# Filler products in three norms, B columns in two column tiles, and a new order of scan units in an eight-core Mamba tower

**Profile.** How to read it: one execution, slowest core, us unless ns; L and a number is a source line. 1 busy time by engine, 2 the same in 40 slices (tenths; PEclk the granted TensorE clock), 3 DMA queues, 4 the chain that set the end, 5 groups by cost and what they waited for, 6 DMA issues and landing times.

```text
span 125.1 us, 2543 instructions; the slowest of 8 cores (121.7 to 125.1 us)
## 1 busy us (share of the span) xinstructions
PE 109.7 (88%) x880; PEld 81.3 (65%) x880; DVE 83.8 (67%) x226; ACT 69.7 (56%) x186; POOL 49.3 (39%) x65
## 2 busy tenths in 40 slices
PE   6869988996898899879889979898989999999970
PEld 2247867874896688668678748776874434747830
DVE  6706699976447999356899746599955489724121
ACT  0343789922567994177899146799703256417100
POOL 4001189934115995221899342499810000000000
PEclk9999999999679999999999999999999999999999
DMA  2876599500007799999999999999200000000000
GB/s 62 216 193 152 111 279 246 143 2 0 8 0 211 159 200 220 215 290 238 271 274 248 259 259 226 250 263 231 87 0 0 5 0 0 0 0 5 0 0 16
DMA packets 8068, 16.70 MB, mean 133 GB/s; under 512 B 1948, under 2 KB 4440, under 8 KB 8056
## 3 DMA queue, kind: packets, MB, share of 16 engines
q1 hardware_dynamic: 7112, 16.19, 53.4%
q10 hardware_dynamic: 944, 0.35, 1.4%
HBM read 16.49 MB, written 0.05 MB: 132 GB/s over the span
## 4 chain that ended last, share of the span: by engine, by line
PE 50%; DVE 16%; issue 12%; DMA 8%; ACT 6%; POOL 5%; ACTq 0%; DVEq 0%; POOLq 0%
PE psY L477 13%; PE psY L616 7%; DVE hs L864 6%; DMA pat_sb<-in_patches_dram 4%; PE psO L489 4%; DMA selc<-in_sel_dram 4%; PE psC L375 3%; POOL dtA L1098 3%; PE psZ L375 3%; PE psC L596 2%; PE psB L596 2%; DVE acc L820 2%; PE psX L607 2%; PE psB L400 1%; ACT rdiag L723 1%
## 5 line engine op out<-in xcount | busy, mean ns | idle before, releaser
L477 PE MATMUL psY<-hs,ident 128*128 128x192 f32 x128 | 24.1, 338 | 0.3
L477 PEld LDWEIGHTS psY<-hs,ident 128*128 128x128 f32 x128 | 20.3, 189 | 3.6 <-DVE hs L885 2.3
L1107 POOL TENSOR_TENSOR hs<-hs,Cb 128x384 f32<-128x384 f32 x20 | 19.5, 996 | 2.4 <-DVE hs L864 2.4
L692 ACT ACTIVATE dA<-dt,na_sb 128x60 f32<-128x60 f32 x72 | 17.7, 330 | 0.0
L1098 POOL TENSOR_TENSOR dtA<-dt,na_sb 128x384 f32<-128x384 f32 x20 | 16.7, 862 | 0.7 <-ACT dt L682 0.7
L526 PE MATMUL psY<-zeros 128*128 128x512 bf16 x31 | 9.6, 459 | 1.0 <-DVE zeros L929 1.0
L698 ACT ACTIVATE dA<-dtA 128x360 f32<-128x360 f32 x20 | 10.0, 501 | 0.3
L442 PE MATMUL psB<-Bd,uT 64*128 64x128 f32 x48 | 7.3, 286 | 1.7 <-ACT Cb L704 1.7
L616 PE MATMUL psY<-wo_sb,hs 128*64 128x192 f32 x96 | 8.5, 329 | 0.0
L712 ACT ACTIVATE squares<-psO 64x192 f32<-64x192 f32 x3 | 1.0, 323 | 13.1 <-PE psO L489 13.1
L774 ACT ACTIVATE dA<-hb 128x384 f32<-128x384 f32 x8 | 4.1, 521 | 6.4 <-DVE hb L1009 6.2
(11 more groups left out here) (175 smaller groups left out, 235.5 us busy)
## 6 DMA issues: line engine op xcount, KB each, us to landing
wo_sb<-in_wo_dram SPq DMA_DIRECT2D x8, 576.0 KB, 17.1
wia_sb<-in_wi_dram SPq DMA_DIRECT2D x8, 288.0 KB, 15.5
inw_sb<-in_in_w_dram SPq DMA_DIRECT2D x3, 576.0 KB, 7.2
bi_sb<-in_bi_dram SPq DMA_DIRECT2D x2, 768.0 KB
wib_sb<-in_wi_dram SPq DMA_DIRECT2D x16, 96.0 KB, 15.7
outw_sb<-in_out_w_dram SPq DMA_DIRECT2D x4, 288.0 KB, 2.9
xpw_sb<-in_xp_w_dram SPq DMA_DIRECT2D x4, 192.0 KB
wia_sb<-in_wi_dram SPq DMA_DIRECT2D x8, 96.0 KB, 15.7
```

What stands on the lines that cost most here:

```text
L477: mm = pe.matmul(y_in, ident[:, :], by_state(unit(hs, i), i)[:, :, n, :], start=False, stop=last, skip_group_check=True)
L692: a = act.activation(seqs(by_state(unit(dA, i), i)[:, c, n, :])[:, :, 1:T], seqs(dt[:, c, :])[:, :, 1:T], ACT.Exp, scale=na_sb[:, l, c, U0 ...
L1107: pool.tensor_tensor(by_state(unit(hs, i), i), by_state(unit(hs, i), i), Cb[:, U0[i]:U0[i] + n, :].unsqueeze(1).to_broadcast([128, C, n, N ...
```

**Starting point.**

- median of 3 runs: 125.61 us (125.56 to 126.67)
- profiled execution: its own time: 127.15 us
- profiled execution: span of the slowest core (core 3): 125.1 us
- spans of the eight cores: 121.7 to 125.1 us
- PE busy: 109.7 us (88%)
- DVE busy: 83.8 us (67%)
- ACT busy: 69.7 us (56%)
- POOL busy: 49.3 us (39%)

**Reference program.**

```python
for l in range(4):
    residual = x
    xin, z = split(x @ inw[l].T)
    xc = silu(causal_conv4(xin, convw, convb))
    dt, Bs, Cs = split(xc @ xpw[l].T, [12, 12 + 16])
    dt = softplus(dt @ dtw[l].T + dtb);  A = -exp(A_log)
    # per step t:  h = exp(dt*A)*h + (dt*xc)*B_t ;  y = sum_n h*C_t
    y = (scan(...) + xc * Dp) * silu(z)
    x = layernorm(y @ outw[l].T) * ln_g[l] + ln_b[l] + residual
```

**Modification.** Filler matmuls on zeros (`keep_busy`) now stand in the norm of layers 0, 1 and 2 (3, 2 and 3 of them); before, only layer 2 had 3. The B columns of the tokens are computed behind the last chunk of `x_proj`, straight into both halves of the partitions, so that one copy replaces two; VectorE splits B and C first and makes that copy afterwards. The transposes of u are issued ahead of the C rows. The root of the variance's scale moves from an exponential's bias into the gain. The lists of units are in another order; SPLIT stays unit 6.

```diff
-DTA_ACT = (3, 6, 7)
+DTA_ACT = (2, 3, 6)
-ACT_ORDER = (("D", 0), ("K", 1), ("K", 2), ("D", 1), ("D", 5), ("K", 0), ("D", 4), ("D", 7), ("D", 2), ("D", 3),
+ACT_ORDER = (("D", 1), ("D", 0), ("K", 0), ("K", 2), ("D", 5), ("K", 1), ("D", 4), ("D", 3), ("D", 7), ("D", 2),
              ("D", 6))
-DVE_ORDER = (("B", 1), ("B", 0), ("V", 0), ("S", 0), ("S", 1), ("S", 5), ("S", 4), ("C", 5), ("S", 2), ("S", 7),
-             ("S", 3), ("C", 7), ("S", 6), ("C", 6))
-POOL_ORDER = (("A", 0), ("A", 1), ("A", 5), ("A", 4), ("A", 2), ("C", 1), ("C", 0), ("C", 4), ("C", 2), ("C", 3))
-PE_ORDER = (("P", 1), ("P", 0), ("P", 2), ("Y", 1), ("Y", 5), ("Y", 0), ("Y", 4), ("Y", 2), ("Y", 7), ("Y", 3),
+DVE_ORDER = (("B", 0), ("B", 1), ("V", 0), ("S", 1), ("S", 0), ("S", 5), ("S", 4), ("C", 5), ("S", 3), ("S", 7),
+             ("S", 2), ("C", 7), ("S", 6), ("C", 6))
+POOL_ORDER = (("A", 1), ("A", 0), ("A", 5), ("A", 4), ("A", 7), ("C", 1), ("C", 0), ("C", 4), ("C", 3), ("C", 2))
+PE_ORDER = (("P", 1), ("P", 0), ("P", 2), ("Y", 1), ("Y", 5), ("Y", 0), ("Y", 4), ("Y", 3), ("Y", 7), ("Y", 2),
             ("Y", 6))
-SLOTS = (0, 1, 2, 3, 4, 0, 5, 1)
+SLOTS = (0, 1, 2, 3, 4, 5, 0, 1)
-BUSY = dict(tok=12, tok_T=1, x_proj=0, norm=3, in_proj=0, hT=13, logits=2)
+BUSY = dict(tok=12, tok_T=1, x_proj=0, norm=(3, 2, 3), in_proj=0, hT=13, logits=2)
...
-        bT_out = psO[0:NTOK, 0:2 * NB_PE]
+        bT_out = psO[:, 0:NB_PE]
...
                 def x_proj(l):
                     for c in range(C):
-                        if c == C - 1:
-                            b_tokens(l, range(C - 1))
                         pe.wait_ge(xc_done, C * l + c + 1)
                         mm = pe.matmul(psB[:, 1, 0:PAD], xpw_sb[:, l, c, :], xc[:, c, :], ...)
                     mm.then_inc(xp_mm, 1)
-                    b_tokens(l, (C - 1,)).then_inc(bT_mm, 1)
+                    b_tokens(l)
+                def b_tokens(l):
+                    for c in range(C):
+                        for h in range(2):
+                            mm = pe.matmul(bT_out[h * NTOK:(h + 1) * NTOK, :], xc[:, c, 0:NTOK], b_weights(l, c, h),
+                                           start=(c == 0), stop=(c == C - 1), skip_group_check=True)
+                    mm.then_inc(bT_mm, 1)
+                def b_weights(l, c, h):
+                    w = xpw_sb[:, l, c, 2 * NST + NB_DVE:3 * NST].rearrange("p (q h n) -> p q h n", h=2, n=2)
+                    return w[:, :, h, :]
...
                     B_rows(l)
+                    u_transposes(l)
                     C_rows(l)
-                    u_transposes(l)
...
                         residual_in(l)
+                        keep_busy(BUSY["norm"][l])
                         if l + 1 < LAYERS - 1:
                             gain_rows(l + 1)
-                        else:
-                            keep_busy(BUSY["norm"])
                         norm_out(l)
...
-                act.activation(rdiag[:, :], dmask[:, :], ACT.Exp, scale=lnv[:, :], bias=root_col[:, :]).then_inc(rdiag_done, 1)
+                act.activation(rdiag[:, :], dmask[:, :], ACT.Exp, scale=lnv[:, :]).then_inc(rdiag_done, 1)
...
                 def x_proj_out(l):
                     dve.wait_ge(xp_mm, l + 1)
                     dve.tensor_copy(dtlow[0:RANK, 0:NTOK], psB[0:RANK, 1, 0:NTOK]).then_inc(dtlow_done, 1)
-                    dve.wait_ge(bT_mm, l + 1)
-                    for h in range(2):
-                        ...
-                        dve.tensor_copy(BT[rows, :]..., bT_out...).then_inc(BT_done, 1)
+                def b_copy(l):          # called after split_parts(l)
+                    dve.wait_ge(bT_mm, l + 1)
+                    dve.tensor_copy(BT[:, :], bT_out).then_inc(BT_done, 1)
...
-                    dve.tensor_copy(gain_sb[:, :], gain_in).then_inc(gain_done, 1)
+                    dve.tensor_scalar(gain_sb[:, :], gain_in, ROOT_SCALE, None, ALU.mult).then_inc(gain_done, 1)
```

More of the change, by code:

```diff
@@ L32 @@
 A_LOG_MAX = 80.0
-VAR_SCALE = 512.0 ** 2
-LN_ROOT_SCALE = math.log(512.0)
+ROOT_SCALE = 512.0
+VAR_SCALE = ROOT_SCALE ** 2
 OFF_DIAGONAL = -200.0
@@ L149, in tower_program @@
         veps_col = sb("veps_col", [NTOK, 1])
-        root_col = sb("root_col", [NTOK, 1])
         dmask = sb("dmask", [NTOK, NTOK])
@@ L298, in tower_program @@
         dsum_done, y2_mm, fin_done, out_done = sem("dsum_done"), sem("y2_mm"), sem("fin_done"), sem("out_done")
-        MISC = 7
+        MISC = 6
         LDLAY, LDFFN, LDEXP = 16 * 3, 16 * 6, 16 * 10
@@ L420, in u_transposes @@
                     pe.wait_ge(u_done, l + 1)
-                    pe.wait_ge(BT_done, 2 * (l + 1))
+                    pe.wait_ge(BT_done, l + 1)
                     for c in range(C):
@@ L763, in _ @@
                 norm_diag(LN1)
-                act.activation(rstd[:, :], lnv[:, :], ACT.Exp, scale=-0.5, bias=root_col[:, :]).then_inc(rstd_done, 1)
+                act.activation(rstd[:, :], lnv[:, :], ACT.Exp, scale=-0.5).then_inc(rstd_done, 1)
                 act.wait_ge(gap_done, 1)
@@ L943, in _ @@
                 dve.memset(veps_col[:, :], VAR_SCALE * EPS).then_inc(misc_set, 1)
-                dve.memset(root_col[:, :], LN_ROOT_SCALE).then_inc(misc_set, 1)
                 dve.memset(hpad[NTOK:2 * NTOK, :], 0.0).then_inc(misc_set, 1)
@@ L963, in _ @@
                     split_parts(l)
+                    b_copy(l)
                     if l == 0:
@@ L997, in _ @@
                 for dst, src in ((hcent[:, 0:D], xtok[:, :]), (hcent[:, D:D + DB], xtok[:, DA:D])):
-                    dve.tensor_scalar(dst, src, mv[:, 0:1], None, ALU.subtract).then_inc(h_done, 1)
+                    dve.tensor_scalar(dst, src, mv[:, 0:1], ROOT_SCALE, ALU.subtract, ALU.mult).then_inc(h_done, 1)
                 dve.wait_ge(hT_mm, 1)
@@ L1085, in diag_B @@
                 def diag_B(l):
-                    pool.wait_ge(BT_done, 2 * (l + 1))
+                    pool.wait_ge(BT_done, l + 1)
                     if l == 0:
```

**Outcome.** Change in run time: -2.8%.

| | before | changed |
|---|---|---|
| median | 126.08 us (125.56 to 126.67, 4 runs) | 122.40 us (122.29 to 123.15, 4 runs) |
| spans of the cores in the profiled execution | 121.7 to 125.1 us | 119.5 to 120.5 us |
| cores with a mean granted clock under 0.988 there | 5 of 8 | 0 of 8 |

The ratio is 0.972, 95% interval 0.965 to 0.979: 3.7 us faster by the medians, where 1.3 us had been forecast, from the 125.61 us known then.

A forecast was written before the change was run, and what follows sets the result against it. Four layers of serial work were taken as the bound: 125.6 - 1.6 (clock) + 0.9 (scan stage) - 0.4 (unit order) = 124.5, set to 124.3 us since VectorE may hide part of GpSimd's delay; range 122.9 to 126.0.

The forecast's parts named there:

- The clock behind layer 0: Norm behind layer 0: three fillers most likely hold TensorE's clock, about -1.6 us on the cores that set the end.
- The scan stage should lose a little: Start of each scan stage: BT comes some 0.5 us later, delaying GpSimd's products; +0.2 to +0.3 us a layer, about +0.9 in all.
- The later B products eat the 0.33 us saved: Start of scan stage: x_proj ends about 0.33 us earlier, but later B products hold back dt_proj, which eats that saving.
- What bounds the stage: Scan stage: GpSimd's 0.3 us delay pushes back the 32 y passes, almost gapless and TensorE's own length.
- The unit order: Scan stage: new order frees outer products from copies of C, but y waits for GpSimd; -0.3 to -0.5 us in all.
- The named way to the other side: Fillers don't hold the clock behind layer 0 and GpSimd's delay is paid in full in four layers: about 126.5 us.

**Why the prediction was wrong.**

The changed kernel ran in 122.40 us against 126.08 us, ratio 0.972 (0.965 to 0.979). The forecast was 124.3 us with a range of 122.9 to 126.0: right in direction, with about a third of the gain. The main cause of the outcome is two gains of like size: a clock drop behind layer 0 that vanished (1.54 us on the cores that had it), and a scan stage that became 0.44 us shorter in each of four layers (1.76 us), which the prediction had booked as longer. Times of the scan stage below are those of layer 2, in us behind the start of the last silu; `gate` is the product with silu(z) that ends the stage.

- **The clock behind layer 0: right.** The prediction said that three fillers hold TensorE's clock there and give 1.6 us. Before, five of eight cores fell behind that norm. On core 3 the granted clock is a mean of 0.53 from 34 to 36 us, near the lower level of 1.2 GHz, and 1.00 from 36 us on; of the 1.5 us ahead of 32 us TensorE had been busy for 0.54 us. It idled for 1.56 us in that norm and for 1.11 us in the next, where no clock fell. The Trainium skill, in "TensorE: Matmul & The Clock Gate", section "What's actually happening", says that the throttled clock is the default and activity releases it; the trace agrees: TensorE was busy throughout from 34 to 36 us, and the clock is 1.00 from there. With the fillers alone added to the kernel before, no core of the profiled execution dropped, and that kernel took 125.03 us (ratio 0.989, 0.981 to 0.997). The stretch over layers 0 to 2 was 42.25 to 42.27 us on all cores, against 43.79 or 43.80 on those that had dropped. Over the executions behind the ratios, 24 of 56 cores of the kernel before, run beside the kernels of the experiments, had a mean clock under 0.988, and 1 of 184 of the kernels with the fillers. Without the fillers behind layers 0 and 1 the changed kernel had 4 of 16, and a ratio of 0.974 (0.965 to 0.983): the drop returns, but what it costs the slowest core of this kernel is not resolved.
- **"The scan stage should lose a little", +0.9 us: this is the step that failed.** The prediction priced the B columns' copy behind the split of B and C with the split's length in the old trace, 0.29 + 0.63 us, and let the diagonal `Bd` that GpSimd makes from that copy, and all behind it, come 0.3 us late. But the second half of the split takes 0.63 us only while GpSimd makes Bd. It started 0.28 us into Bd and ended 0.08 us behind Bd's end; with the split first it takes 0.23 us. The Trainium skill, in "SBUF — State Buffer", section "Who interferes with whom", says that a VectorE instruction with two SBUF inputs and a GpSimd instruction that reads SBUF contend for a port under an exclusive lock; the traces agree, 0.63 us in all 128 instances of the four kernels measured with the late split and 0.22 or 0.23 in all 128 of the four with the early one. So Bd started at 1.66 instead of 1.73, earlier and not later.
- **"The later B products eat the 0.33 us saved" in x_proj: mis-sized.** x_proj's output was read 0.26 us earlier, and only 0.08 us of it was lost again. dt and the first product dt*A on GpSimd came 0.18 us earlier. With the B columns made as before (products ahead of x_proj's last chunk, two copies, split behind them), and the rest changed, that product was at 2.74 instead of 2.56 and the gate at 13.75 instead of 13.57: 0.18 us a layer.
- **What bounds the stage: wrongly named.** The prediction let the last products, the y passes of TensorE, follow GpSimd. In every kernel the gate comes 2.3 us behind VectorE's second C product, and VectorE had waited early in the stage, 0.19 us in layer 2, for the transposed u. The transposes stood behind the B and C rows on TensorE, and those waited for the slow late split. The proof is two kernels that differ only in the place of the transposes, both with the late split: GpSimd's first products start at 1.73 and 2.74 in both, but the copy of the transposed u comes at 4.03 with the transposes ahead of the C rows and at 4.31 behind them, and the gate at 13.75 and 14.01. Either an early split or transposes ahead of the C rows removes that wait: with the early split the C rows could go first again and the gate stayed at 13.57. That the two parts do the same is why undoing either one shows less than the gain.
- **The unit order, -0.3 to -0.5 us: the size near, the reason wrong.** It was put down to outer products freed from copies of C. Undone in the changed kernel it costs 0.13 us a layer, 0.5 us in all, as a scan then waits for an exponential that ends 0.03 us before it; the y passes start at the same moment, 7.73. With the late split, and the transposes behind the C rows, the new order gives nothing: the gate is at 14.01 as before. So the 0.13 us comes only together with the earlier start of the stage.
- **Not priced at all:** without its bias the exponential that makes `rdiag` takes 0.35 us instead of 0.44, in all 32 instances of each kernel, on the chain in the norms. From the gate of layer 1 to the last silu of layer 2 it is 6.78 us instead of 6.88, with two fillers in between. Behind layer 2, where TensorE then waited for VectorE's `cent` instead, nothing came of it (6.88 in both). No run puts the bias back alone, so this cause is read from the traces and not tested.

The sum with what the runs showed, for a core that had dropped: 1.54 + 4 x 0.44 + about 0.3 for the norms = 3.6 us. For a core that hadn't, 2.1 us: such cores had spans of 121.7 to 122.4 us before, and all eight lie at 119.5 to 120.5 us after. The distance between 3.6 and the 3.7 us of the medians is inside the interval. The slowest spans of the two profiled executions are 4.6 us apart, and the other 1.0 us lies in the start of the program and is most likely luck: core 3 of the kernel before reached the last silu of layer 0 at 14.06 us, when all others had at 12.2 to 13.4, having waited for its first inputs, and core 1 of the changed kernel at 13.04. In the other kernels measured here the cores reach it anywhere from 11.90 to 13.82 us.

The named way to the other side (fillers fail, GpSimd's delay paid in full) had neither half.

**What to carry to other kernels.**

An instruction's length in the old trace may hold a wait for an engine beside it: before pricing a new order with it, look at what GpSimd does in the same stretch, and whether the instruction ends when GpSimd's does. Follow VectorE's and TensorE's in-order lists as far as the stage's last gate; the engine that starts the last group of passes need not be the one that ends it. Where cores of one program differ in span by a fixed amount, look at the granted clock of each in the windows, and put filler matmuls into TensorE's wait ahead of the drop.

**What the runs showed of the hardware.**

- In the profiled execution of the kernel before the drop costs the same 1.54 or 1.55 us on each of five cores, though it began at different points (clock 0.87 from 30.5 to 32 us on core 5, still 1.00 on core 3). It is no constant: in the changed kernel without fillers behind layers 0 and 1 it cost 1.2 us on one core and 2.9 us on another.
- VectorE's subtraction of two 128x64 SBUF tiles took 0.63 us beside a GpSimd product that had started first, in four kernels, and 0.23 us otherwise. VectorE's scans over 128x384, with one operand in PSUM, took 0.92 to 0.95 us in every kernel, most of them beside GpSimd's products.
- Twelve fp32 weight loads of 64 columns with six moving columns each, in two column tiles, took 0.43 us, and their matmuls 0.52 us from first to last. The four passes with twelve moving columns behind the last chunk, in one tile, held the chain of the kernel before for 0.33 us.
- An exponential over 64x64 took 0.44 us with a bias read from a column and 0.35 us without it, scale from a column in both.
